# Moving three transfers and one conversion in an adaptive-layer-norm mixture-of-experts kernel

### What is the reference?

```python
ys  = cond * scale                                  # one vector per batch entry
d   = rsqrt((ys*ys) @ (weight*weight) + EPS)
z   = ((x * ys[:, None, :]) @ weight) * d[:, None, :]
logits = z @ Wr + br
routed = top-2 of softmax(logits), renormalised
h   = relu(z @ W1[e] + b1[e])                       # for each expert e
y_e = h @ W2[e] + b2[e]
out = x + sum_e routed[e] * y_e
```

### What was edited?

Three independent edits.

- The late z store of group 2 stays in chunk 6 of block 3; that of group 3 goes to chunk 0 of block 5.
- The first four copies of x (rows of the first half) stay in block 0; the other four go, one each, to chunk 4 of blocks 4, 5, 6 and 7. Each half has its own semaphore. The adds of blocks 0 to 12, which touch only the first half, wait for the first semaphore; the later ones for the second too.
- In small blocks VectorE converts the third quarter's low part behind chunk 0 instead of chunk 1.

```diff
-        s_init = sem("s_init")
+        s_init = [sem(f"s_init{k}") for k in range(2)]
...
             def scatter_add(b, tail=False):
-                pool.wait_ge(s_init, INIT * 16)
+                pool.wait_ge(s_init[1], INIT // 2 * 16)
...
                 if b == 1:
-                    pool.wait_ge(s_init, INIT * 16)
+                    pool.wait_ge(s_init[0], INIT // 2 * 16)
...
             def copy_x(i):
                 rows = T // INIT
-                act.dma_start(out[ds(i * rows, rows), :], x[ds(i * rows, rows), :]).then_inc(s_init, 16)
+                act.dma_start(out[ds(i * rows, rows), :], x[ds(i * rows, rows), :]).then_inc(s_init[i * 2 // INIT], 16)
...
-                if b < 2 and c % 2 == 0:
-                    copy_x(b * HC // 2 + c // 2)
+                if b == 0 and c % 2 == 0:
+                    copy_x(c // 2)
+                if b in (4, 5, 6, 7) and c == 4:
+                    copy_x(b)
...
-                if (b, c) == (3, 6):
+                if (b, c) in ((3, 6), (5, 0)):
+                    g = 2 if b == 3 else 3
                     act.wait_ge(s_latepick, N_PICK)
-                    for g in range(2, NG):
-                        act.dma_start(z_rows[ds(g * GT * P, GT * P), :].rearrange("(n p) z -> p n z", p=P),
-                                      z_of_group[g]).then_inc(s_zst[g], 16)
+                    act.dma_start(z_rows[ds(g * GT * P, GT * P), :].rearrange("(n p) z -> p n z", p=P),
+                                  z_of_group[g]).then_inc(s_zst[g], 16)
...
-                    if c == 1:
+                    if c == (0 if tail else 1):
                         weights_lo(b, 2)
```

More of the change, by code:

```diff
@@ L530, in _ @@
                     load_weights(g % E, k)
-            sp.wait_ge(s_init, INIT * 16)
+            for k in range(2):
+                sp.wait_ge(s_init[k], INIT // 2 * 16)
             for k in range(NQ):
```

### Where does the old version spend its time?

How to read it: one execution, slowest core, us unless ns; L and a number is a source line. 1 busy time by engine, 2 the same in 40 slices (tenths; PEclk the granted TensorE clock), 3 DMA queues, 4 the chain that set the end, 5 groups by cost and what they waited for, 6 DMA issues and landing times.

```text
span 881.7 us, 20479 instructions
## 1 busy us (share of the span) xinstructions
PE 841.1 (95%) x6220; PEld 825.0 (94%) x6220; DVE 716.6 (81%) x1423; ACT 564.7 (64%) x1009; POOL 456.5 (52%) x427
## 2 busy tenths in 40 slices
PE   5996999999999999999999999999999999999995
PEld 4975999899999999999999999999999999998994
DVE  3795888899999888878878887888788788788885
ACT  6765765688777665565556655665655565677774
POOL 6973338355444445455545444554545455464553
PEclk9998999999999999999999999999999999999998
DMA  7896958845353454425443543352443435674772
GB/s 238 291 316 204 335 178 203 236 110 117 70 147 66 96 119 96 118 43 129 96 104 48 136 102 85 53 139 49 90 96 73 114 46 127 184 200 112 204 191 24
DMA packets 55097, 118.65 MB, mean 135 GB/s; under 512 B 7344, under 2 KB 33360, under 8 KB 54416
## 3 DMA queue, kind: packets, MB, share of 16 engines
q1 hardware_dynamic: 25040, 69.48, 24.3%
q0 software_dynamic: 25632, 35.96, 24.0%
q10 hardware_dynamic: 4384, 12.71, 4.1%
HBM read 91.34 MB, written 35.17 MB: 143 GB/s over the span
## 4 chain that ended last, share of the span: by engine, by line
PE 75%; DVE 9%; ACT 6%; issue 5%; DMA 2%; ACTq 2%; DVEq 1%; POOL 0%; SPq 0%; POOLq 0%
PE psum L1650 12%; PE psum L1651 12%; PE psum L1652 12%; PE psum L1668 11%; PE psum L1666 11%; PE psum L1667 11%; ACT w_hi L782 2%; DVE w_lo L1393 2%; ACT h L853 2%; PE psum L1628 2%; DMA raw<-in_experts 2%; DVE early_row_hot L1116 1%; DVE y L1423 1%; PE psum L1541 1%; PE psum L1542 1%
## 5 line engine op out<-in xcount | busy, mean ns | idle before, releaser
L853 ACT ACTIVATE h<-psum,b_all 128x384 f32<-128x384 f32 (+1 forms) x376 | 209.8, 559 | 236.3 <-PE psum L1652 223.7
L1666 PE MATMUL psum<-w_hi,h_hi 128*128 128x256 f32 x1056 | 296.8, 281 | 2.6 <-DVE h_lo L1455 2.6
L1668 PE MATMUL psum<-w_hi,h_lo 128*128 128x256 f32 x1056 | 296.0, 280 | 0.2 <-issue 0.2
L1667 PE MATMUL psum<-w_lo,h_hi 128*128 128x256 f32 x1056 | 296.0, 280 | 0.0
L1650 PE MATMUL psum<-z_hi,w_hi 128*128 128x384 f32 (+1 forms) x752 | 250.5, 333 | 10.0 <-DVE w_lo L1393 6.9
L1393 DVE TENSOR_TENSOR w_lo<-raw,w_hi 128x1024 fp32r<-128x1024 f32 x190 | 231.8, 1220 | 22.4 <-ACT w_hi L782 21.9
L1651 PE MATMUL psum<-z_lo,w_hi 128*128 128x384 f32 (+1 forms) x752 | 245.3, 326 | 0.0
L1652 PE MATMUL psum<-z_hi,w_lo 128*128 128x384 f32 (+1 forms) x752 | 245.1, 326 | 0.0
L1455 DVE TENSOR_TENSOR h_lo<-h,h_hi 128x384 fp32r<-128x384 f32 (+1 forms) x376 | 200.5, 533 | 33.4 <-ACT h L853 21.7
L782 ACT ACTIVATE w_hi<-raw 128x1024 fp32r<-128x1024 f32 x190 | 200.7, 1057 | 11.5 <-PE psum L1668 9.7
L1666 PEld LDWEIGHTS psum<-w_hi,h_hi 128*128 128x128 f32 x1056 | 199.7, 189 | 5.1 <-issue 3.6
(11 more groups left out here) (237 smaller groups left out, 760.6 us busy)
## 6 DMA issues: line engine op xcount, KB each, us to landing
raw<-in_experts SPq DMA_DIRECT2D x96, 512.0 KB
x_buf<-in_xT SPq DMA_DIRECT2D x12, 512.0 KB, 8.7
z_rows<-z_all ACTq DMA_DIRECT2D x2, 2112.0 KB, 16.5
d_rep<-d_rows SPq DMA_DIRECT2D x3, 1056.0 KB, 6.8
z_rows<-z_all SPq DMA_DIRECT2D x1, 2112.0 KB, 12.2
z_rows<-z_once SPq DMA_DIRECT2D x1, 2112.0 KB, 14.5
raw<-in_xT SPq DMA_DIRECT2D x4, 512.0 KB, 9.2
out<-y,idx_put POOLq DMA_INDIRECT x91
```

What stands on the lines that cost most here:

```text
L853: act.activation(h[c % NHP][:, 0:width], h_ps[c % n_h][:, 0:width], ACT.Relu, bias=b1_all[:, ds(e, 1), c]).then_inc(s_relu, 1)
L1666: pe.matmul(yp, hi, w2(w_hi, c), start=(c == 0), stop=False)
L1667: pe.matmul(yp, hi, w2(w_lo, c), start=False, stop=False)
L1668: ins = pe.matmul(yp, lo, w2(w_hi, c), start=False, stop=(c == HC - 1))
```

### How fast was the old version?

| | |
|---|---|
| median of three runs | 882.74 us |
| profiled execution | 883.57 us (span 881.7 us) |
| granted TensorE clock | 0.993 of full speed |
| TensorE matmul busy | 841.1 us (95%) |
| VectorE busy | 716.6 us (81%) |
| ScalarE busy | 564.7 us (64%) |
| GpSimd busy | 456.5 us (52%) |
| DMA, mean | 135 GB/s |

### What did the forecast say?

TensorE bounds the kernel, so time is won only where it stands still: 0.77 + 2.79 + 2.6 = 6.2 us off the profiled 883.57 us gives 877.4, or 876.6 us for a median; range 872.0 to 880.5 us.

### What happened to the run time?

Faster: a run takes 0.61% less time than it did.

The changed kernel takes 876.6 us (median of five runs, 875.74 to 877.7) against 882.74 us (880.61 to 885.93): a ratio of 0.9939, with 95% between 0.9925 and 0.9953. Matmuls are busy 842.5 us against 841.1 us, at a granted clock of 0.991 against 0.993, so what went is standing still and not work.

A forecast was written before the change was run, and what follows sets the result against it.

The forecast's parts named there:

- The second store: Blocks 3 and 4: moving the second late z store to block 5, chunk 0 gains 2.79 us; bounds 0 and 2.79.
- 4 to 7 us after the store: Block 5, ScalarE's queue: when the store's hold would end, holding the chunk 4 copy 0 to 2 us; costed at 0.
- The small blocks: Nine small blocks: earlier third-quarter w_lo gains 0.29 us each, 2.6 us in all; 0.39 us wait returns at chunk 6.
- chunk 1 late: Small blocks: chunk 1 late by more than 0.15 us, TensorE's wait only changes its name; 879.2 us, chance 0.12.
- The copies: Start of block 2: four copies leaving block 1 remove the wait for the third quarter's load, 0.77 us; bounds 0 and 0.77.
- The new collision with the weight loads: Expert changes into blocks 6 and 8: moved copies meet weight loads; 0 to 1.8 us lost, taken as 0.
- The stall of GpSimd: Before GpSimd's first scatter: the 20.07 us stall goes, costed at nothing since TensorE waited for nothing the scatter fed.
- The sum: Whole kernel: 0.77 + 2.79 + 2.6 = 6.2 us gained; 876.6 us forecast for a median.

### Why was the prediction right, step by step?

- **The second store: right.** 2.79 us expected, 2.84 us found in blocks 3 and 4, and the store alone gave 2.3 us by its ratio. The copy some 5 us behind the store, costed at nothing, was indeed issued in 0.65 us at most. The bracket "4 to 7 us after the store" for the end of the hold was too long for ScalarE's queue, where it ends 3.6 to 4.4 us behind the store's start in all runs. SyncE's queue, from which the 6622 ns were taken, holds longer: there the load behind the second early z store ends its issue 6.9 to 8.0 us behind that store's start. In the kernel after:

```profile
52.37 0.96 SPq L471 DMA_DIRECT2D z_rows<-z_once  x1
53.38 6.99 SPq L475 DMA_DIRECT2D raw<-in_experts  x1
```

  Why the two queues differ is not shown; the copy some 5 us behind the store was safe on the one where it stands. The Trainium skill ("DMA: Bandwidth & Descriptors", Issuing engines are not separate DMA queues) says that the sequencer's time to start a DMA is usually small relative to the DMA. Directly behind a store of this size it is not small: 3.23 us for a copy and 3.94 us for a store (landed 16.5 us after its issue began), against some 0.4 to 0.5 us alone.
- **The small blocks: right, with two small errors that cancel.** 12.58 us expected, 12.60 found; wait moved to chunk 6, 0.39 us expected and 0.41 found (wanted at 820.34 + 2.10 = 822.44, started at 822.85). The transposes were taken to hold TensorE for 0.45 us, but the next matmul starts 0.32 us after theirs (819.21 to 819.53). So `w_lo` (819.40, plus 0.13) still binds at chunk 4, and the 0.10 us, counted as saved there, is still paid: 0.38 us in the row. It goes with the transposes as much as with a pause, as a steady block of the kernel after shows, where the last `w_lo` had been done for 6.3 us (VectorE, then TensorE):

```profile
365.09 1.23 DVE L1396 TENSOR_TENSOR w_lo<-raw,w_hi 128x1024 fp32r<-128x1024 f32 x1 [0.50 <-ACT w_hi L783]
...
372.20 0.62 PE L1631 MATMUL psum<-ident_r,z_row 128*128 128x128 f32 x6
372.66 0.41 PE L1653 MATMUL psum<-z_hi,w_hi 128*128 128x384 f32 x1
372.90 0.34 PE L1654 MATMUL psum<-z_lo,w_hi 128*128 128x384 f32 x1
```

  The step came 0.11 us early and lost 0.10 us. Neither touches the block's length, which the end of the fourth quarter's `w_lo` sets (822.72, where the forecast's sum puts it at 822.71 in this block). Chunk 1's `h_lo` was ready at 819.64 + 0.43 + 0.13 = 820.20 for a product at 820.34: 0.14 us of slack where 0.15 was claimed, so the rival "chunk 1 late" had little room to spare and did not happen.
- **The copies: the place right, the term mis-sized.** 0.77 us is what one profiled execution paid. Two other kernels with the copies in their old places paid nothing (17.33 us for block 2), the one with the copies bunched paid 0.83 us, and the copies alone gave 0.05%, 0.4 us, with an interval that holds none. A fair term would have been 0.3 to 0.4 us (a third of 0.77, or the 0.05%); the bounds 0 to 0.77 were right and the choice of the upper end was not. That the total still came out hides this: what is left over is well inside the spread of the runs (875.74 to 877.7).
- **The new collision with the weight loads: no loss, and close.** The bound was 13.6 us between issue and use. The load for block 6, in the kernel after:

```profile
L475 SPq DMA_DIRECT2D raw<-in_experts x1: 328/328/328, 178.7 to 178.7; - x1
...
DMA to landing us min/median/max: 11.5/11.5/11.5
```

  It landed 2.2 us before its use at 192.37, beside one copy and the moved store; the like load with neither beside it took 4.8 us (the kernel with the third quarter alone). The load for block 2, freed of the copies, took 4.9 us instead of 14.51.
- **The stall of GpSimd: rightly costed at nothing.** Its first add into `out` waits 4.7 us instead of 20.07, and none of the gain is there.
- **The sum: right, and partly by chance.** The three terms, 6.2 us, are all in the two traces; the ratio gives 5.4 us (4.1 to 6.6). Taking the median of the runs as base and not the profiled execution, which was 0.83 us above it, was what brought the forecast to 876.6.

### What carries over to other kernels?

Behind a store like this one (2112 KB), leave some 5 us before the next request on an engine that computes, or give the engine nothing to do behind it: on ScalarE's queue 5.3 us were enough here and 2.07 were not, while SyncE's queue held up to 8 us behind the store. The cost is not the transfer but the compute instruction standing behind the held issue. Copies of 1 MB behind each other held little, so look at the issue times and not at the size alone. When a wait is taken away, work out which time the next operand becomes usable before counting the whole wait as won: here 0.68 us were listed, 0.27 us per block were won, and moving the next conversion gave twice that again. A wait for a load beside other transfers that one trace shows need not be paid in every execution: of three profiled with the copies in their old places, one paid it.

### What did the runs show of the hardware that was not expected?

- A request on ScalarE's queue right behind a 2112 KB store was held in both kinds tried: 3.18 to 3.94 us for a second store, 3.23 us for a 1 MB copy, and still 1.64 us for a store that came 2.07 us later. On SyncE's queue a 512 KB load behind such a store took 6.5 to 7.6 us to issue. A 1 MB copy right behind another took 0.61 us. What inside the chip holds the request no run shows.
- One and the same weight load of 512 KB landed in 3.4 to 5.3 us with no copies beside it (four kernels; 4.9 in the kernel after), and in 12.7, some 14.4 and 14.51 us with three or four.
- The first matmul after a pause of only 0.25 us takes 0.38 us instead of 0.28. The first product directly behind transposes takes about as much more without any wait: 0.41 us instead of 0.33 to 0.34 in the steady blocks (372.66).
